# A state-space mixer: the skip term D x moves from TensorE's diagonal products to VectorE and GpSimd

## The diff under test

The diagonal matrices and the products with them are gone from TensorE. D comes in as one number per head on all partitions. VectorE, behind the scores of a chunk, multiplies the turned x by D into `xsk`. In a batch's first chunk, where no state comes in, VectorE adds `xsk` in place of its copy out of PSUM; in the other chunks GpSimd adds `xsk` to `y1`, and VectorE adds that sum as before. `turn_gated` now waits for `xsk` of the next chunk, since this is the last reader of the turned x.

```diff
@@ GpSimd
+            def add_skip(b, c):
+                n = b * CH + c
+                pool.wait_ge(y1_ready, b * 3 + c)
+                pool.wait_ge(xsk_ready, n + 1)
+                pool.tensor_tensor(y1[:], y1[:], xsk[:], ALU.add).then_inc(y1_skipped, 1)
+
...
             def mixer(b, more):
                 for c in range(CH if more else CH + 3):
                     one, two, nxt = behind(b, c, 1), behind(b, c, 2), ahead(b, c, more)
+                    if 0 < c < CH:
+                        add_skip(b, c)
@@ ScalarE
             def front_silu(b):
                 for m in range(CF):
                     act.wait_ge(conv_step, 18 * b + 6 * (m // 2) + 5 + m % 2)
-                    act.wait_ge(skip_done, CH * b)
+                    act.wait_ge(yoff_ps, 3 * b)
@@ VectorE
+            def skip_x(b, c):
+                n = b * CH + c
+                dve.wait_ge(y2_ready, n)
+                dve.tensor_tensor(heads(xsk[:]), heads(XTB[:]), per_head(skip), ALU.mult).then_inc(xsk_ready, 1)
+
...
                 if c > 0:
-                    dve.wait_ge(y1_ready, b * 3 + c)
+                    dve.wait_ge(y1_skipped, b * 3 + c)
                     dve.tensor_tensor(y2[:], YB[:], y1[:], ALU.add).then_inc(y2_ready, 1)
                 else:
-                    dve.tensor_copy(y2[:], YB[:]).then_inc(y2_ready, 1)
+                    dve.wait_ge(xsk_ready, n + 1)
+                    dve.tensor_tensor(y2[:], YB[:], xsk[:], ALU.add).then_inc(y2_ready, 1)
...
                     if nxt:
                         x_dt(*nxt)
                         scores(*nxt)
+                        skip_x(*nxt)
...
-            for f in range(XT):
-                dve.tensor_scalar(diag_d[:, f, :], ident[:], skip[:, f:f + 1], None, ALU.mult).then_inc(diag_ready, 1)
@@ TensorE
-            def skipped(b, c):
-
-                n = b * CH + c
-                toks = slice(c * P, (c + 1) * P)
-                pe.wait_ge(y2_ready, n)
-                for f in range(XT):
-                    last = pe.matmul(YB[:, f * P:(f + 1) * P], xc[:, f, toks], diag_d[:, f, :], start=f == 0, stop=False)
-                last.then_inc(skip_done, 1)
-
             def scan(b, c):
...
                 pe.wait_ge(xd_ready, n + 1)
+                pe.wait_ge(y2_ready, n)
                 for h in range(HEADS):
-                    last = pe.matmul(YB[:, h * HD:(h + 1) * HD], mt[:, h, :], xd[:, h * HD:(h + 1) * HD], start=False, stop=h == HEADS - 1)
+                    last = pe.matmul(YB[:, h * HD:(h + 1) * HD], mt[:, h, :], xd[:, h * HD:(h + 1) * HD], start=h == 0, stop=h == HEADS - 1)
...
             def turn_gated(b, c):
...
                 pe.wait_ge(yg_ready, n + 1)
-                pe.wait_ge(xd_ready, n + 2 if c < CH - 1 or not isinstance(b, int) or b < BATCH - 1 else n + 1)
+                pe.wait_ge(xsk_ready, n + 2 if c < CH - 1 or not isinstance(b, int) or b < BATCH - 1 else n + 1)
...
                     if 0 < c < CH:
                         from_state(b, c)
-                    if c < CH:
-                        skipped(b, c)
```

More of the change, by code:

```diff
@@ L97, in program @@
         seg_col = mb("seg_col", [P, HEADS, P], F32R)
-        diag_d = mb("diag_d", [P, XT, P])
+        xsk = mb("xsk", [P, DI])
         conv_s = mb("conv_s", [P, CF * (TAPS + 1)])
-        head_s = mb("head_s", [P, 2 * CH * HEADS + XT])
+        head_s = mb("head_s", [P, 2 * CH * HEADS + HEADS])
         norm_s = mb("norm_s", [P, XT])
@@ L250, in program @@
         numbers_ready, slots_ready, experts_ready = sem("numbers_ready"), sem("slots_ready"), sem("experts_ready")
-        u0_loaded, skip_done = sem("u0_loaded"), sem("skip_done")
+        u0_loaded, xsk_ready, y1_skipped = sem("u0_loaded"), sem("xsk_ready"), sem("y1_skipped")
         xn2_saved = [sem(f"xn2_saved{i}") for i in range(2)]
@@ L1065, in _ @@
             scores(0, 0)
+            skip_x(0, 0)
             dve.wait_ge(u_loaded, 16)
@@ L1390, in turn_x @@
                 elif n == 1:
-                    pe.wait_ge(xd_ready, 1)
+                    pe.wait_ge(xsk_ready, 1)
                 for f in range(XT):
@@ L1537, in _ @@
             front_sums(0)
-            pe.wait_ge(diag_ready, 4 + XT)
+            pe.wait_ge(diag_ready, 4)
             segments(0, 0, 0)
@@ L1697 @@
     head = np.concatenate([by_tile(L0_attn_dt_bias), by_tile(L0_attn_A_log),
-                           np.repeat(np.asarray(L0_attn_D), HD).reshape(XT, P).T], 1)
+                           np.broadcast_to(np.asarray(L0_attn_D), (P, HEADS))], 1)
     norm = np.asarray(L0_attn_norm_w).reshape(XT, P).T
```

## The computation

```python
xBC = silu(conv_b + causal_conv(xBC, conv_w))          # x, Bm, Cm
xd = x * dt[..., None]
y = Y_diag(Cm, Bm, xd) + Y_off(Cm, previous state)     # within the chunk, from the state
y = y + x * D[None, None, :, None]                     # the skip: one D per head
yg = y * silu(z)
y = yg * rsqrt(mean(yg * yg) + EPS) * norm_w
return y @ W_out.T
```

## The kernel as it stood

| what | before |
|---|---|
| time, median of 3 runs | 748.59 us (747.32 to 751.49) |
| profiled execution, time | 751.18 us |
| its span in the profile | 749.4 us |
| TensorE busy in the span | 643.1 us (86%) |
| VectorE busy | 566.3 us (76%) |
| ScalarE busy | 435.7 us (58%) |
| GpSimd busy | 377.2 us (50%) |
| TensorE busy, 60 to 100, 100 to 140, 140 to 180, 180 to 220, 220 to 260 us | 38.19, 38.34, 36.09, 38.10, 33.75 of 40 us each |
| VectorE busy in the same stretches | 31.39, 33.98, 32.45, 32.22, 25.14 us |
| GpSimd busy in the same stretches | 12.82, 17.02, 17.06, 11.75, 17.56 us |

### One profiled run, no edit

One profiled execution on the slowest core, in us unless ns is written; L12 is line 12 of the kernel. 1 busy time (PEld: TensorE's weight loads), 2 busy tenths in 40 slices (PEclk: granted clock), 3 DMA queues, 4 the chain that ended last, 5 costly groups with the idle time before them and its releaser, 6 DMA issues.

```text
span 749.4 us, 14402 instructions
## 1 busy us (share of the span) xinstructions
PE 643.1 (86%) x4079; PEld 568.9 (76%) x4079; DVE 566.3 (76%) x909; ACT 435.7 (58%) x821; POOL 377.2 (50%) x323
## 2 busy tenths in 40 slices
PE   3959989989989789999999978898898898889830
PEld 2647768868877667888888868888888888888820
DVE  6767888897887467764344449999999999999935
ACT  3654764764673242342223248888888888888821
POOL 2024254154164200144467717777778778778734
PEclk9989999999999679999999999999999999999985
DMA  9700000000000073022282042111110111111036
GB/s 319 273 1 1 8 15 8 9 14 7 7 14 15 15 317 126 22 79 84 78 322 58 0 162 92 42 36 34 42 42 28 42 42 34 36 42 35 28 129 229
DMA packets 30676, 54.12 MB, mean 72 GB/s; under 512 B 4525, under 2 KB 26836, under 8 KB 29236
## 3 DMA queue, kind: packets, MB, share of 16 engines
q1 hardware_dynamic: 25924, 40.49, 15.4%
q0 software_dynamic: 4432, 9.33, 3.6%
q10 hardware_dynamic: 288, 3.93, 1.3%
HBM read 35.08 MB, written 18.65 MB: 72 GB/s over the span
## 4 chain that ended last, share of the span: by engine, by line
PE 55%; DVE 18%; issue 13%; ACT 5%; DVEq 5%; DMA 2%; POOL 0%; ACTq 0%; SPq 0%; POOLq 0%
PE bank L1317 14%; PE bank L1319 12%; PE bank L1318 12%; DVE x2l L1244 5%; PE bank L1435 3%; DVEq L1239 3%; DVE rhl L1254 2%; PE bank L1426 2%; PE bank L1410 1%; DVE res L1310 1%; PE bank L1418 1%; ACT xc L566 1%; DVE gate L1077 1%; DVE hl L1079 1%; DVE xsl L1248 1%
## 5 line engine op out<-in xcount | busy, mean ns | idle before, releaser
L1244 DVE TENSOR_TENSOR x2l<-wres,x2h 128x768 fp32r<-128x768 f32 x117 | 185.5, 1611 | 11.9 <-ACT x2h L765 11.2
L496 POOL TENSOR_TENSOR x2l<-wres,x2h 128x512 fp32r<-128x512 f32 (+1 forms) x78 | 153.3, 1966 | 69.6 <-ACT x2h L765 68.6
L765 ACT ACTIVATE x2h<-wres 128x768 fp32r (+2 forms) x195 | 155.6, 839 | 1.7 <-issue 1.0
L1317 PE MATMUL bank<-x2h,xsh 128*128 128x256 f32 (+1 forms) x312 | 102.9, 330 | 28.3 <-DVE xsl L1248 28.2
L1319 PE MATMUL bank<-x2h,xsl 128*128 128x256 f32 (+1 forms) x312 | 95.8, 307 | 0.0
L1318 PE MATMUL bank<-x2l,xsh 128*128 128x256 f32 (+1 forms) x312 | 95.6, 306 | 0.0
L1317 PEld LDWEIGHTS bank<-x2h,xsh 128*128 128x128 f32 x312 | 58.6, 188 | 38.0 <-issue 35.0
L484 POOL DMA_INDIRECT slot_x<-xg,slot_i x32 | 34.7, 1083 | 85.7 <-DVE slot_i L1181 47.3
L701 ACT ACTIVATE hh<-gate 128x512 fp32r<-128x512 f32 x40 | 25.3, 632 | 76.1 <-DVE gate L1077 76.1
L1317 PE MATMUL bank<-x2h,wh 128*128 (+1 forms) x160 | 63.7, 398 | 1.9 <-DVE wl L1198 1.7
L1318 PE MATMUL bank<-x2l,wh 128*128 (+1 forms) x160 | 63.4, 396 | 0.0
(11 more groups left out here) (247 smaller groups left out, 1766.1 us busy)
## 6 DMA issues: line engine op xcount, KB each, us to landing
wres<-experts_dram SPq DMA_DIRECT2D x8, 1920.0 KB, 12.7
slot_x<-zero SPq DMA_DIRECT2D x1, 4992.0 KB, 22.7
xg<-slot_x SPq DMA_DIRECT2D x38, 128.0 KB, 2.0
wres<-chosen_y SPq DMA_DIRECT2D x16, 256.0 KB, 5.4
wres<-experts_dram ACTq DMA_DIRECT2D x2, 1920.0 KB, 9.3
xn_d<-xn SPq DMA_DIRECT2D x16, 128.0 KB, 1.7
xg<-xn_d SPq DMA_DIRECT2D x8, 256.0 KB, 2.7
out_dram<-res SPq DMA_DIRECT2D x8, 256.0 KB, 4.4
```

The lines of the kernel that those rows point to most:

```text
L496: pool.tensor_tensor(piece(w_low, i), resident(e, i), piece(w_high, i).bitcast(F32), ALU.subtract).then_inc(w_low_ready[i], 1)
L765: act.activation(piece(w_high, i), resident(e, i), ACT.Copy).then_inc(w_high_ready[i], 1)
L1244: dve.tensor_tensor(piece(w_low, i), resident(e, i), piece(w_high, i).bitcast(F32), ALU.subtract).then_inc(w_low_ready[i], 1)
L1317: pe.matmul(out, ah, bh, start=start, stop=False)
```

## Timing with the edit

Change in run time: +0.97%.

The changed kernel takes 756.20 us (median of 8 executions, 755.13 to 761.72) against 749.92 us before (8 executions, 747.32 to 751.69): ratio 1.0097, 95% interval 1.0067 to 1.0127, so about 6 us slower. The profiled execution took 760.18 us with a mean granted TensorE clock of 0.941; that is 4 us above the median (six of the eight took 755 to 757 us at 0.946 to 0.952), so the profile overstates what the clock took.

What follows compares the result with a forecast made beforehand. TensorE, with hardly any idle time, was taken to bound the mixer's middle chunks: 8.0 us won there, less 5.4 + 0.7 = 6.1 us lost at boundaries and in the first batch, leaves about 2 us: 746.6 us, range 741.5 to 751.5 us.

Steps and rivals of the forecast that it cites:

- TensorE bounds the middle chunks, so 9 x 0.89 = 8.0 us are won: Middle and last chunks of the first three batches: without the diagonal products each gains 0.89 us, 8.0 us in all.
- The last batch wins nothing: Last batch: a chain of latencies with no front work between, so removing the diagonal products gains nothing there.
- 1.8 us lost at each of three boundaries: Batch boundaries: the turn of the gated rows waits for the product by D, starting 1.8 us later; 5.4 us in all.
- 0.7 us lost in the first batch: First batch: 0.7 us lost, where the scan waits for data anyway.
- The way to the slow side, 754.7 us: Middle chunks: late product by D or GpSimd's additions delaying its square roots cancel 8.0 us; 6.1 us stay; slower: 0.15.
- Chunk 1 to 2: Second chunk of each of the first three batches, counted among the nine chunks that win 0.89 us each.

## Review

### Why the prediction was wrong

The forecast was a gain of about 2 us; measured was a loss of 6.3 us.

**Main cause.** VectorE's new product by D reads the turned x in a PSUM bank that TensorE wants for the turn of the gated rows. Issued behind the scores, it holds the bank at each of the three batch boundaries (from the last chunk of a batch to the first of the next), and the turn has to wait until it is through: TensorE idled 8.0 us there in all, a part of it the room that the removed products left. With this product moved ahead of the scores at the boundaries, and all else as in the change, the kernel took 747.14 us, 0.42% less than before; with the product and the wait alone added to the old kernel it took 756.50 us, 0.89% more. The forecast had this wait, but also a gain of 8.0 us in the other chunks to outweigh it, and that gain did not come. Intervals below are those between the starts of VectorE's additions that end two chunks, in the profiled executions.

- **TensorE bounds the middle chunks, so 9 x 0.89 = 8.0 us are won: this step failed.** From the second to the third chunk the interval was the same before the change as after it (14.83 and 14.84 us in the second batch); from the third to the fourth it fell by 0.2 us. The nine intervals that were to win 8.0 us grew by 2.34 us in all. With the products left out and nothing put in their place the whole kernel gained 4.3 us, 745.94 us, and the interval from the second to the third chunk stayed at 14.83 us. A TensorE without gaps on the chain was taken for a bound. It was level with a second chain: the next batch's convolution steps on VectorE stand ahead of the rows from the state, and the product for the new state waits for those rows. The freed 0.89 us came back as 0.93 us of idling in front of it, with the change and with the products merely left out alike. That the convolution steps are what delays those rows is read from the order in the trace; no run moved them.
- **The last batch wins nothing: wrong, on the good side.** Its three intervals fell by 0.64, 0.64 and 0.65 us, 1.93 us together.
- **1.8 us lost at each of three boundaries: the mechanism was right, the term too small.** The turn of the gated rows came 1.68 us later at the second boundary. Behind it the same matmuls took 1.80 us longer, as the granted clock was 0.54 from 160 to 165 us, near its lower level; the forecast had no term for this. The clock had fallen to 0.50 before TensorE began to wait, so the wait is not shown to be what let it fall. The three intervals grew by 1.98, 3.51 and 3.91 us in the profiled execution, 9.40 instead of 5.4 us; the first grew least, as the clock had been low there before the change too (0.50 from 99 to 102 us). That execution was 4 us longer than the median one, so the clock's part is probably smaller as a rule. In the old kernel with the product and the wait alone added the clock stayed at 1.00 at all three boundaries and the interval was 10.4 us, about 2 us over the 8.3 to 8.6 us of boundaries that kept their clock before.
- **0.7 us lost in the first batch: too small.** The first chunk's end came 0.56 us later, and the second chunk, counted among the gains, took 0.59 us more, 1.15 us in all.
- **The way to the slow side, 754.7 us, came near the outcome partly by luck.** Its sum was that the 8.0 us vanish and the losses of 6.1 us stay. They vanished, but not for its reasons: VectorE did not reach the product too late in the middle chunks (TensorE waited for it at the three boundaries alone), and the list of waits shows no engine that waited for GpSimd's additions. And the losses near 6 us are a balance: in the profiled execution the boundaries lost 9.40 us and chunk 1 to 2 lost 3.00 us, while the last batch won 1.93 us and what lies behind the mixer 1.6 us.
- **Chunk 1 to 2, which the forecast took for a clean gain of 0.89 us.** In the second batch it took 12.0 us before at the full clock; with the products left out and nothing in their place it took 11.1 us at the full clock in the third, so the gain can be had when the clock holds. In the profiled execution of the change the clock fell behind the boundary again, and the interval was 14.2 us. This loss does not come from the held bank: with the product by D ahead of the scores it was 14.05 and 14.17 us. Whether the missing products let the clock fall there is not shown; the kernel before had 13.95 us once, with them.

Why the clock falls in one execution and holds in another is open. With TensorE products whose results are dropped put into the gap at the boundary the clock there was 0.57 (758.66 us), but it had fallen ahead of them; with such products in every chunk it held in the profiled execution (755.68 us), but two others were 3 to 5 us longer at a lower mean clock.

### What to carry to other kernels

An operation moved to another engine lengthens the life of what it reads: look for who waits to overwrite that buffer, and put the reader where its engine idles anyway; here one place in VectorE's list turned 0.97% slower into 0.42% faster. A chain that shows one engine without gaps does not say that it alone is the bound: before counting its freed time, look at how early the results of the other engines arrive at the next wait behind it. And where slow matmuls stand behind a wait, look at the last matmul ahead of it before blaming the wait for the clock: here that one was slow already.

### What the runs showed of the hardware

The granted clock fell ahead of the long wait at the boundary, not in it. At the second boundary of the changed kernel it went from 1.00 (up to 160 us) to 0.50 (from 160.5 us), the lower of its two levels, while TensorE's idling of 2.56 us began behind that, at 160.8 us. The matmul in between took 0.41 us, against 0.27 us in the kernel before and in the old kernel with the product and the wait alone added. TensorE's idle times just ahead of the fall were 1.14 and 0.41 us; the kernel before had 1.14 and 0.40 us there and kept the clock at 1.00. And in the old kernel with the product and the wait added TensorE worked only 2.31 us from 155 to 160 us, with a wait of 1.68 us up to 160.5 us, and the clock was 1.00 from 155 to 170 us. So neither the idling just before nor the busy time of one such stretch says here what is granted.

A VectorE product of 128x512 took 0.68 us with its large input in PSUM, each of 16 times (675 to 683 ns), beside GpSimd at work as well as alone. With this input in SBUF it took 1.52 or 1.53 us six times of 16, beside GpSimd operations on SBUF data. The Trainium skill, page "SBUF — State Buffer", section "Who interferes with whom", says that a VectorE instruction with two SBUF inputs contends with a GpSimd instruction that reads SBUF, and that one with at most one SBUF input, outside the two-port modes, does not. The traces agree: the product from SBUF that took 1.53 us, from 191.99 to 193.52 us, ran beside GpSimd's operations of 190.95 to 192.97 and 192.93 to 194.42 us, while the one from PSUM in the changed kernel, started at 187.62 us inside such an operation (186.58 to 188.60 us), took 0.68 us. It is not always VectorE that is held up: at 181.76 us the product from SBUF took 0.68 us, inside a GpSimd operation that took 2.89 us, against 1.04 us for the same operation at 169.00 us.
